# A graph layer and 30 feed-forward steps: fewer zero products at the start, another queue for one weight, and an earlier place for two graphs' weighing

## The edit

The first run of zero products has 8 in place of 15, and the one between the gathers of duo 0 and duo 1 goes. The load of `gw_sb` moves from SyncE's DMA queue to ScalarE's, ahead of the load of the last two duos' adjacency. ScalarE copies the gathered graphs 0 and 1 before it normalizes duo 1, and TensorE weighs them before it gathers duo 1.

```diff
-WARM_AT_START = 15
+WARM_AT_START = 8
@@ sync
             load(sp, x_in, x, (2, 4), x_loaded[2])
-            sp.dma_start(gw_sb[:], gw).then_inc(gw_loaded, 16)
@@ scalar
             load(act, adj_in, adj_t, (1, 2), adj_loaded[1])
+            act.dma_start(gw_sb[:], gw).then_inc(gw_loaded, 16)
             load(act, adj_in, adj_t, (2, 4), adj_loaded[2])
...
             cast_adj(1)
-            normed(1)
             for g in range(DUO):
                 copy_h(g)
+            normed(1)
             act.wait_ge(adj_loaded[2], 16)
@@ tensor
-            for j in range(PER_WAVE):
-                if j == 1:
-                    pe.wait_ge(hi_ready[1], 1)
-                    warm_up(WARM_PER_MASK, into=h_ps[3][:, 0:P])
+            def gathers(j):
                 for c in range(PARTS):
                     for e in range(DUO):
                         gather(j * DUO + e, c)
-            for g in (0, 1, 2):
+
+            gathers(0)
+            for g in range(DUO):
                 weigh(g)
+            gathers(1)
+            weigh(2)
             gather(4, 0)
             gather(5, 0)
             weigh(3)
```

## The program it belongs to

```python
def _L0_gnn_ref(x, adj, relation, weight, bias):      # R = 4 relations
    rel_ids = jnp.arange(1, weight.shape[0] + 1, dtype=relation.dtype)
    masks = (relation[None] == rel_ids[:, None, None, None]).astype(x.dtype)
    h = jnp.einsum('rbnm,bmd->rbnd', masks, x)        # the "gather"
    y = jnp.einsum('rbnd,rdo->bno', h, weight)        # the "weighing"
    return y + bias

def _L0_ffn_ref(x, ln_w, ln_b, W, b):
    def step(h, _):
        h = h + 0.01 * jnp.tanh(h)
        h = h * jax.nn.sigmoid(h)
        h = _layernorm(h, ln_w, ln_b)
        h = jnp.einsum('bsc,dc->bsd', h, W) + b
        return (h, None)
    x, _ = jax.lax.scan(step, x, None, length=30)
    return x

# x, adj: (64, 128, 128)
x = x + _L0_gnn_ref(_layernorm(x, axis=-1), L0_gnn_adj, adj, L0_gnn_weight, L0_gnn_bias)
x = x + _L0_ffn_ref(_layernorm(x, axis=-1), L0_ffn_ln_w, L0_ffn_ln_b, L0_ffn_W, L0_ffn_b)
```

## Where the time went without the edit

| | us |
|---|---|
| profiled execution, own time | 155.0 |
| its span (slowest core; all 152.4 to 153.2) | 153.2 |
| PE busy | 147.5 (96%) |
| DVE busy | 143.5 (94%) |
| ACT busy | 136.0 (89%) |
| POOL busy | 62.4 (41%) |
| first product of the feed-forward steps (L844) starts | 23.69 |

### Its profile

One profiled execution on the slowest core, in us unless ns is written; L12 is line 12 of the kernel. 1 busy time (PEld: TensorE's weight loads), 2 busy tenths in 40 slices (PEclk: granted clock), 3 DMA queues, 4 the chain that ended last, 5 costly groups with the idle time before them and its releaser, 6 DMA issues.

```text
span 153.2 us, 4249 instructions; the slowest of 8 cores (152.4 to 153.2 us)
## 1 busy us (share of the span) xinstructions
PE 147.5 (96%) x1212; PEld 138.9 (91%) x1212; DVE 143.5 (94%) x520; ACT 136.0 (89%) x533; POOL 62.4 (41%) x253
## 2 busy tenths in 40 slices
PE   7969999999999999999999999999999999999991
PEld 7848989999999999999999999999999999999991
DVE  0798999999999999999999999999999999999993
ACT  3475569999999999999999999999999999999990
POOL 4004716555633434443433444444343343444341
PEclk9999999999999999999999999999999999999999
DMA  5840000000000000000000000000000000000003
GB/s 105 179 143 0 6 0 0 4 4 0 0 2 4 2 0 0 4 2 0 0 6 2 0 2 4 0 0 6 0 2 0 4 0 0 2 9 0 0 0 137
DMA packets 1607, 2.43 MB, mean 16 GB/s; under 512 B 176, under 2 KB 816, under 8 KB 1584
## 3 DMA queue, kind: packets, MB, share of 16 engines
q1 hardware_dynamic: 1152, 1.64, 3.5%
q10 hardware_dynamic: 432, 0.52, 1.9%
HBM read 1.64 MB, written 0.52 MB: 14 GB/s over the span
## 4 chain that ended last, share of the span: by engine, by line
PE 80%; DVE 11%; DMA 2%; ACT 2%; issue 2%; POOL 0%; DVEq 0%; POOLq 0%
PE ps L844 35%; PE ps L827 25%; PE ps L833 15%; PE ps L838 4%; DVE st L528 3%; DMA x_in<-in_x 2%; DVE H L663 1%; DVE part L606 1%; DVE mask L619 1%; DVE o_sb L727 1%; DVE x L651 1%; DVE part L613 1%; ACT xn L419 1%; POOL xg L339 0%; DVE root L568 0%
## 5 line engine op out<-in xcount | busy, mean ns | idle before, releaser
L844 PE MATMUL ps<-w_eff,g_t 128*128 128x128 f32 x480 | 70.7, 280 | 0.0
L844 PEld LDWEIGHTS ps<-w_eff,g_t 128*128 128x128 f32 x480 | 60.5, 191 | 1.8
L827 PE MATMUL ps<-T,ident 128*128 128x128 f32 x348 | 56.1, 279 | 0.0
L727 DVE SCALAR_TENSOR_TENSOR ps<-ps,root,b_row 128x128 f32<-128x128 f32 x174 | 54.8, 345 | 0.1
L528 DVE BATCH_NORM_STATS2 st<-G 128x6 f32<-128x256 f32 x120 | 48.6, 426 | 1.2
L827 PEld LDWEIGHTS ps<-T,ident 128*128 128x128 f32 x348 | 47.8, 191 | 0.6
L470 ACT ACTIVATE T<-ps 128x128 f32<-128x128 f32 x174 | 44.7, 275 | 0.0
L382 POOL TENSOR_SCALAR factors<-st 128x8 f32<-128x8 f32 (+1 forms) x90 | 19.8, 220 | 54.5 <-DVE st L528 52.1
L488 ACT COPY g_t<-ps 128x256 f32<-128x256 f32 x120 | 41.5, 381 | 0.0
L833 PE MATMUL ps<-ident,G 128*128 128x128 f32 x180 | 33.7, 290 | 0.0
L479 ACT ACTIVATE G<-ps 128x256 f32<-128x256 f32 x60 | 23.4, 389 | 0.0
(11 more groups left out here) (61 smaller groups left out, 96.5 us busy)
## 6 DMA issues: line engine op xcount, KB each, us to landing
out<-o_sb SPq DMA_DIRECT2D x2, 256.0 KB, 2.2
adj_in<-in_adj ACTq DMA_DIRECT2D x2, 128.0 KB, 4.2
x_in<-in_x SPq DMA_DIRECT2D x2, 128.0 KB, 4.0
x_in<-in_x SPq DMA_DIRECT2D x1, 256.0 KB, 7.5
adj_in<-in_adj ACTq DMA_DIRECT2D x1, 256.0 KB, 8.4
gw_sb<-in_L_gnn_weight SPq DMA_DIRECT2D x1, 256.0 KB, 8.2
rows<-in_vectors SPq DMA_DIRECT2D x1, 256.0 KB, 7.0
fw_sb<-in_L_ffn_W SPq DMA_DIRECT2D x1, 64.0 KB, 7.9
```

Source lines behind the costliest of these rows:

```text
L727: done = stt(out=into, in0=result_ps[g], scalar=root_of(g), in1=x1b[:, j, e] if final else b_row[:], op0=ALU.mult, op1=ALU.add)
L827: nc.tensor.matmul(u_ps[g], ident[:], T[:, j, e], start=False, stop=True, skip_group_check=True).then_inc(sum_ready[g], 1)
L844: nc.tensor.matmul(result_ps[g], g_t[:, j, e], w_eff[:], start=False, stop=True, skip_group_check=True).then_inc(product_ready[g], 1)
```

## A guess before measuring

In the first 14 of 153 us the chain over VectorE, then GpSimd's bias addition, was taken to set the end; its shift of +0.3 us, +0.8 with a remainder, gave 157.2 us, range 155.3 to 158.7.

## On the chip

The kernel now needs 1.4% more time.

The changed kernel took 157.76 us (median of 11 runs, 156.74 to 159.91); the kernel before, measured beside it, 155.48 us (10 runs). The ratio is 1.0136, 95% interval 1.0085 to 1.0186: slower by about 2.1 us.

What follows compares the result with a forecast made beforehand.

Steps and rivals of the forecast that it cites:

- strongest way to slower: TensorE, idle before the weights land, runs 16 passes in 3.4 us; duo 2's low part 1.5 us late or more: 158.9 us.
- TensorE's moved work is off the chain: First 14 us: VectorE, then GpSimd's bias addition, set the end; what moves on TensorE is not on that chain.
- ScalarE's order: Copies ahead of duo 1's normalization end it near 9.75 us, not 9.31, shifting VectorE's chain by about 0.3 us.
- The zero products: At the start: fourteen passes fewer free TensorE, but duo 0's banks come at most 0.1 or 0.2 us sooner.
- The weights' landing: Load of the gather's weights takes the last adjacency's place, landing at 9.3 to 10.0 us; duo 1's gathers wait for it.
- the wait mostly hidden: Delay of the third duo's normalization behind duo 1's late gathers: mostly hidden by the wait for GpSimd's addition.
- Duo 2's normalization: After duo 1's gathers, done near 12.4 us: the third duo's normalization comes 1 to 1.5 us later than before.
- the 30 steps: The part behind the first 14 us, said to be untouched by the change.

## Afterwards

### Why the prediction was right on the side and the range, and wrong on the size

The changed kernel measured 157.76 us against 155.48 us. The prediction had it slower within 2%, at 157.2 us, which was +0.3 to +0.8 us over the 156.8 us then known of the kernel before. The measured loss was 2.1 us. That the two times lie only 0.6 us apart is luck: the 156.8 us was the median of two runs and stood 1.3 us above the later 155.48 us, on which the same sum gives 155.8 to 156.3 us. Point by point:

**The main cause: TensorE idles until the weights land, and the clock of some cores falls.** The prediction had this as its strongest way to slower, outside the likely sum: 3.4 us for the 16 passes and 158.9 us in all, 2.1 us over the kernel before as then known. It was the rule: 10 of 11 runs had a core with a mean clock of 0.989 or less. On the one in the profiled execution TensorE was idle for 1.90 us ahead of the first weighing, the granted clock went to 0.50 for 3.4 us, and the 16 passes took 3.65 us in place of 2.02; its span was 155.8 us where the others had 153.7 to 154.7. The metric is the slowest of eight cores, so a fall on 28% of the cores (25 of 88) is paid in nearly every run. With six zero products put into that idle time, and nothing else changed, no core of 80 fell and the time was 156.65 us: 1.1 of the 2.1 us. The step that failed is the one that left this out of the sum, with the words that TensorE's moved work is off the chain: it judged TensorE by what waits for its results, and not by what its idle time does to its own rate. On the core that fell, the chain of work that ended last ran over the weights' landing, the slow weighing and duo 1's gathers.

The Trainium skill, "TensorE: Matmul & The Clock Gate", section "HAM oscillation — how this bites in real kernels", describes matmuls that a DMA wait separates from the next burst, so that this burst starts at half clock. The trace of core 6 agrees in this: 1.90 us of waiting for a DMA, then 0.50. The waits that the section describes are longer, about 3 to 5 us, and each ends at half clock; here 1.90 us was enough on core 6, while core 2 waited 1.90 us as well and stayed at 1.00. So an idle stretch of this length makes a fall more frequent and not certain.

**Why the kernel before seldom fell.** It had no idle stretch of TensorE over 1.04 us there in its profiled execution: fifteen zero products reached up to duo 0's gathers, and one more cut the stretch between the duos. With the zero products alone reduced, 10 of 80 cores fell and the time was 156.16 us. With TensorE's order alone put back into the changed kernel they still fell (8 of 32, 157.23 us), as the stretch between the duos was idle again, for 1.4 to 2.9 us; that its zero product would have stopped this was not tried by itself. There a fall cost a core 1.25 us and not 2.1. The traces show the difference: in the changed kernel VectorE's first addition of a weighed result came 3.12 us after the start of GpSimd's bias addition on the fallen core and 0.77 to 0.95 us on the others, for duo 1's gathers stood behind the slow weighing; with the order put back it came after 0.77 to 0.78 us on the fallen cores too, and these lost 1.3 us against the others only between that addition and the first product of the steps. Such falls also came without the change (5 cores of 152), so it made something rare frequent.

**ScalarE's order: right, by rows.** The prediction said that the two copies ahead of duo 1's normalization shift VectorE's chain by about 0.3 us. From duo 0's low part to duo 1's it measured 2.66 us before and 2.94 both in the changed kernel and with the idle time bridged (means of eight cores), +0.28. No run changed ScalarE's order alone. An estimate from median spans of cores at full clock comes out near it: with ScalarE's order, the queue and the zero products changed, but not TensorE's order, they stood 0.8 us above the kernel before; the zero products alone made 0.15 of that and the queue alone 0.4, so 0.25 us is left.

**The zero products: mis-sized.** The prediction let duo 0's gathers end 0.1 to 0.2 us sooner; their end moved from 7.85 to 8.8 us before to 7.3 to 7.9 after, 0.75 us sooner on the mean of the cores. The gain was idle time for TensorE, and hence harm. It was not dispensable either: with fifteen zero products back and ScalarE's new order kept, duo 0's gathers hold up the copies and the normalization behind them, VectorE was idle for 1.89 us on one core (from duo 0's low part to duo 1's 3.90 us in place of 2.94, mean of the cores), and the time was 157.0 us though the clock fell on one core of 32 only.

**The weights' landing: said too late; the wait mostly hidden: right at full clock.** Said was 9.3 to 10.0 us; the weights landed at 8.2 to 9.6 us, on seven of eight cores before 9.3, and the weighing began at 8.4 to 9.8 us. Duo 2's normalization came 1.5 us later than before (mean of the seven cores at full clock), as said. With the idle time bridged, the wait from the start of GpSimd's bias addition to VectorE's first addition grew by 0.12 us and from there to the first product of the steps by 0.16.

**The queue: left out.** Issuing the weights' load took ScalarE 0.45 us ahead of its table load (2.12 us before, 2.60 after), and the 30 steps, which the prediction called untouched, took 130.2 us and not 129.7 from their first product on: 0.24 and 0.14 us in two distances between steps, at the same ones on all cores, with 0.20 us on ScalarE in the first that ends on nothing that the profile shows. The load moved alone showed both (steps 130.1 us, time 155.79 against 155.33, an interval that holds no difference); the load alone put back into the changed kernel took both away, and the time was 158.34 us, for TensorE's idle stretch grew to 2.83 us on a core. It is a small true cost and not the main one. The Trainium skill, "DMA: Bandwidth & Descriptors", section "Issuing engines are not separate DMA queues", says that loads issued from different engines share the same 16 DMA engines, so that another issuer saves only the time of issuing. The runs agree: issued 0.46 us sooner, the weights landed at 8.2 to 9.6 us and not at 8.3 to 10.3, on the mean 0.5 us sooner.

**The sum, for cores at full clock** (means, before to bridged): to duo 0's low part +0.12, ScalarE's order +0.28, waits after GpSimd's start +0.28, the steps +0.52, together 1.2 us, as the spans have it (152.8 to 154.0). With 1.1 us for the falling clock on the slowest core this makes 2.3 us, close to the measured 2.1.

Open: why the steps lengthen with one more instruction in ScalarE's program. Where the instructions of an engine lie, and when they are fetched, is a guess; it was not tried. The two distances named make 0.38 of the 0.52 us; the rest was not traced to a place. Open too is why the clock falls on one core and not on another with the same idle stretch.

### What to carry to other kernels

Zero products that keep TensorE busy up to the first data, and one between two bursts, can be worth keeping although nothing waits for them: before removing one, look at the length of the idle stretch it cuts. When work is reordered so that it waits for a load, count the engine's own slower rate behind the wait, and remember that the slowest of eight cores pays for a fall that one core in four has. A DMA issue put on a compute engine's queue cost that engine 0.45 us at that place, here ahead of the first work on the critical chain.

### What was not expected of the hardware

- Idle stretches of equal length gave different clocks: 1.90 us led to 0.50 on core 6 and to nothing on cores 1 and 2 of the same execution of the changed kernel. In the kernel before with fewer zero products, stretches of 1.23 and then 0.72 us led to 0.50 on one core and a single one of 2.06 us to nothing on another. With the idle time bridged (at most 0.60 us ahead of the weighing in the profiled execution) none of 80 cores fell.
- At the start the zero products' rate rose at different times on different cores of the same kernel, from one pass in 0.21 us to one in 0.11: the first 36 passes took 5.94 to 6.88 us before, at a granted clock shown as 1.00 throughout. The granted clock of the rows does not show the slow rate of the start.
- One more DMA issue in ScalarE's program lengthened two steps 50 and 100 us later by 0.24 and 0.14 us, within 0.01 us the same on all eight cores.
